# Softmax attention on one core: layernorm inside the phase by chunks, first projections in four banks, rotation on two engines

## The edit

The separate layernorm phase ahead of softmax attention is dropped (the entry 4 leaves NORMED_APART). Inside the attention phase, statistics, scaling and transposes go by chunks of four tiles; the inverse standard deviation is a power on GpSimd instead of a square root on ScalarE and a reciprocal on VectorE. The high and low parts are made from the transposed PSUM bank, and xT is copied after. The first batch's four q and k projections each get one of the four score banks, k first (UNITS is reordered for all pairs). GpSimd finishes the rotation of the two k units, VectorE that of the two q units, the second of these after the first step's row maxima. The second v projection and the second batch's two chunks come after the first step's scores. The first two steps wait for the rotations they read.

```diff
-    UNITS = [(kk, kind) for kk in range(2) for kind in range(2)]
-    NU, NV = len(UNITS), 2
+    UNITS = [(0, 1), (1, 1), (1, 0), (0, 0)]
+    NU, NV, ON_POOL = len(UNITS), 2, 2
...
+            def invert_std(c):
+                at = slice(TPC * c, TPC * c + TPC)
+                pool.wait_ge(moments_done, TPC * (c + 1))
+                pool.tensor_scalar(var_eps[:, at], moments[:, at, 1], LN_EPS, None, ALU.add).then_inc(var_done, 1)
+                pool.wait_ge(var_done, c + 2)
+                pool.tensor_tensor(rstd[:, at], var_eps[:, at], power[:, :], ALU.pow).then_inc(rstd_done, 1)
...
+            invert_std(0)
+            invert_std(1)
             split_qk(0)
+            invert_std(2)
+            invert_std(3)
             pool.wait_ge(s.tables_loaded, 16)
-            for u in range(NU):
-                rope(0, 0, u, u)
+            for u in range(ON_POOL):
+                rope(0, 0, u, None)
...
+                bank = projected[:, :]
                 if kind == "rope":
+                    if isinstance(half, int) and half == 0:
+                        bank = score[:, 512 * number:512 * number + 512]
...
-                if n % PHASE == 0:
-                    pe.wait_ge(rope_done, p * (2 * NU) + (b * NU + NU))
+                first = isinstance(p, int) and p == 0 and b == 0
+                if first and n == 0:
+                    pe.wait_ge(first_swapped, NU)
+                    pe.wait_ge(rope_done, ON_POOL)
+                    pe.wait_ge(first_roped, 1)
+                elif first and n == 1:
+                    pe.wait_ge(first_roped, 2)
+                elif n % PHASE < 2 and not first:
+                    pe.wait_ge(rope_done, on_pool(p * 2 + b, NU - 2 + n % PHASE))
...
+            def turn_input(c):
+                if c >= 2:
+                    pe.wait_ge(xT_done, c - 1)
+                for t in tiles(c):
+                    pe.wait_ge(normed_done, t + 1)
+                    mm = pe.transpose(turned[:, c % 2, P * (t % TPC):P * (t % TPC) + P], s.normed[:, t, :], s.ident[:, :])
+                mm.then_inc(x_turned, 1)
+
+            turn_input(0)
+            turn_input(1)
             for u in range(NU):
-                project(0, 0, "rope", u, u, 0)
-            for g in range(NV):
-                project(0, 0, "v", g, NU + g, 0)
+                project(0, 0, "rope", u, None, 0)
+            project(0, 0, "v", 0, None, 0)
...
                     if p is not None:
                         scores(p, n)
+                    if isinstance(p, int) and p == 0 and n == 0:
+                        project(0, 0, "v", 1, 1, 0)
+                        turn_input(2)
+                        turn_input(3)
...
+            def round_input(c):
+                act.wait_ge(x_turned, c + 1)
+                copy(x_hi[:, c, :], turned[:, c % 2, :]).then_inc(x_rounded, 1)
+
+            def keep_input(c):
+                act.wait_ge(x_split, c + 1)
+                copy(token_chunk(s.xT, c), turned[:, c % 2, :]).then_inc(xT_done, 1)
...
+            round_input(0)
+            round_input(1)
+            keep_input(0)
+            keep_input(1)
+            copy_v(0, 0, 0)
+            copy_v(0, 0, 1)
...
                         exp(p, n, 0)
...
+                    if opening:
+                        round_input(2)
...
                         exp(p, n, 1)
+                    if opening:
+                        keep_input(2)
+                        round_input(3)
+                        keep_input(3)
...
+            def first_swap(u):
...
+                dve.wait_ge(proj_done, u + 1)
+                dve.tensor_tensor(with_cos, bank, s.rope[:, 2 * kind, 512 * kk:512 * kk + 512], ALU.mult)
+                dve.stream_shuffle(with_sin, bank, HALVES_SWAPPED).then_inc(first_swapped, 1)
+
+            def first_rope(u):
...
+                dve.tensor_tensor(with_sin, with_sin, s.rope[:, 2 * kind + 1, at], ALU.mult).then_inc(first_step, 1)
+                dve.wait_ge(first_step, u - ON_POOL + 1)
+                dve.tensor_tensor((q, k)[kind][:, 0, at], with_cos, with_sin, ALU.add).then_inc(first_roped, 1)
+
+            x_stats(0)
+            x_stats(1)
+            x_stats(2)
+            norm(0)
+            norm(1)
+            low_input(0)
+            x_stats(3)
+            low_input(1)
             dve.wait_ge(s.tables_loaded, 16)
             for u in range(NU):
-                if u < 2:
-                    low_input(u)
-                rope(0, u)
-            for c in range(2, NC):
-                low_input(c)
+                first_swap(u)
+            first_rope(2)
+            norm(2)
+            norm(3)
...
                             row_max(p, n, heads)
+                    if isinstance(p, int) and p == 0 and n == 0:
+                        first_rope(3)
+                        low_input(2)
+                        low_input(3)
...
-NORMED_APART = (1, 4)
+NORMED_APART = (1,)
```

More of the change, by code:

```diff
@@ L934, in softmax_attention_phase @@
         x_hi, x_lo = sb("x_hi", [P, NC, 512], F32R), sb("x_lo", [P, NC, 512], F32R)
+        stats, moments = sb("stats", [P, NT, 6]), sb("moments", [P, NT, 2])
+        var_eps, rstd, power, spare = sb("var_eps", [P, NT]), sb("rstd", [P, NT]), sb("power", [P, TPC]), sb("spare", [P, 1])
         q, k = sb("q", [P, B, T]), sb("k", [P, B, T])
@@ L950, in softmax_attention_phase @@
         rope_step, rope_done = sem("rope_step"), sem("rope_done")
+        stats_done, moments_done, var_done, rstd_done = sem("stats_done"), sem("moments_done"), sem("var_done"), sem("rstd_done")
+        normed_done, x_turned, xT_done = sem("normed_done"), sem("x_turned"), sem("xT_done")
+        first_swapped, first_step, first_roped = sem("first_swapped"), sem("first_step"), sem("first_roped")
         score_done, max_done, exp_done = sem("score_done"), sem("max_done"), sem("exp_done")
@@ L969, in jobs_before, with tiles, on_pool @@
         def jobs_before(p, n):
-            return p * N + (NJ - 2 + n) if not (isinstance(p, int) and p == 0 and n < PHASE) else NJ + n
+            return p * N + (NV - 2 + n) if not (isinstance(p, int) and p == 0 and n < PHASE) else NV + n
+        def tiles(c):
+            return range(TPC * c, TPC * c + TPC)
+        def on_pool(half, u):
+            return u + 1 if isinstance(half, int) and half == 0 else half * NU + (u + 1 - (NU - ON_POOL))
         def half_of(p, n):
@@ L1007, in before_job @@
             return jobs_before(p, n)
-        LAST_JOBS = PAIRS * N + NJ - 2 - NJ
+        LAST_JOBS = PAIRS * N + NV - 2 - NJ
         @block.sync
@@ L1050, in _ @@
                 pool.sem_inc(semaphore, free_at)
+            pool.memset(power[:, :], -0.5).then_inc(var_done, 1)
             pool.memset(zeros[:, :, :], 0.0).then_inc(w_rounded, 1)
             pool.wait_ge(w_rounded, 1)
+            def invert_std(c):
[4 more added lines that the diff above has]
+                pool.tensor_tensor(rstd[:, at], var_eps[:, at], power[:, :], ALU.pow).then_inc(rstd_done, 1)
             def split_qk(p):
@@ L1063, in rope @@
                 at = slice(512 * kk, 512 * kk + 512)
-                pool.wait_ge(projection_copied, jobs + 1)
+                if jobs is None:
+                    pool.wait_ge(first_swapped, u + 1)
+                else:
+                    pool.wait_ge(projection_copied, jobs + 1)
                 pool.tensor_tensor(by_sin[:, u % 2, :], by_sin[:, u % 2, :], s.rope[:, 2 * kind + 1, at], ALU.mult)\
                     .then_inc(rope_step, 1)
-                pool.wait_ge(rope_step, half * NU + (u + 1))
+                pool.wait_ge(rope_step, on_pool(half, u))
                 pool.tensor_tensor((q, k)[kind][:, b, at], by_cos[:, u % 2, :], by_sin[:, u % 2, :], ALU.add)\
@@ L1090, in project @@
                     pe.wait_ge(v_loaded, pair * 16 + 16)
-                if not (isinstance(jobs, int) and jobs == 0):
+                if jobs is not None:
                     pe.wait_ge(projection_copied, jobs)
+                bank = projected[:, :]
                 if kind == "rope":
+                    if isinstance(half, int) and half == 0:
+                        bank = score[:, 512 * number:512 * number + 512]
                     kk, which = UNITS[number]
@@ L1097, in project @@
                     for number, (w, x) in enumerate(((w_hi, x_hi), (w_hi, x_lo), (w_lo, x_hi))):
-                        mm = pe.matmul(projected[:, :], w[:, which, :], x[:, 2 * b + kk, :], start=(number == 0),
+                        mm = pe.matmul(bank, w[:, which, :], x[:, 2 * b + kk, :], start=(number == 0),
                                        stop=(number == 2))
@@ L1101, in project @@
                 else:
+                    if isinstance(half, int) and half < 2:
+                        pe.wait_ge(xT_done, 2 * b + number + 1)
                     for j in range(TPC):
@@ L1131, in turn @@
             def turn(p, n, of_head):
+                if isinstance(p, int) and p == 0 and n == 0:
+                    pe.wait_ge(xT_done, NC)
```

(46 more changed lines are left out.)

## What the kernel has to compute

```python
x = x + _L1_attn_ref(_layernorm(x, axis=-1), L1_attn_W_qkv, L1_attn_W_o)
...
qkv = jnp.einsum('bsm,qhdm->bqhsd', x, W_qkv)
...
qk_rot = qk * cos + _rotate_half(qk) * sin
...
scores = jnp.where(causal, -jnp.inf, scores) / sqrt(DK)
attn = jax.nn.softmax(scores, axis=-1)
out = jnp.einsum('bhqk,bhkd->bhqd', attn, V)
```

## Where the time went without the edit

| what | us |
|---|---|
| time, median of 3 runs | 1456.59 |
| the profiled execution's own time | 1462.4 |
| its span in the profile | 1460.4 |
| TensorE busy in the span | 1271.5 (87%) |
| VectorE busy | 1024.2 (70%) |
| ScalarE busy | 789.5 (54%) |
| GpSimd busy | 454.0 (31%) |
| last update of x by the phase before, start | 555.29 |
| last xT copy of the layernorm phase, start | 566.09 |
| first projection: first matmul to VectorE's first read | 570.71 to 572.40 |
| starts of the four first q and k projections | 570.71, 573.84, 576.93, 580.03 |
| one power on GpSimd for four tiles' variances (128x4) | 1.04 |

### Its profile

How to read it: one execution, slowest core, us unless ns; L and a number is a source line. 1 busy time by engine, 2 the same in 40 slices (tenths; PEclk the granted TensorE clock), 3 DMA queues, 4 the chain that set the end, 5 groups by cost and what they waited for, 6 DMA issues and landing times. The chain is left out here.

```text
span 1460.4 us, 29034 instructions
## 1 busy us (share of the span) xinstructions
PE 1271.5 (87%) x9600; PEld 940.4 (64%) x9600; DVE 1024.2 (70%) x2104; ACT 789.5 (54%) x1640; POOL 454.0 (31%) x465
## 2 busy tenths in 40 slices
PE   3776389787999995899999999999999986899998
PEld 2633346475777773566777777777777765677776
DVE  4745757567799996566666666666666655699997
ACT  2434235254777782455455555545554543777775
POOL 1224433143344432323222222223232201244441
PEclk9988669888999996899999999999999998999999
DMA  4000000000333320000000000000000000133332
GB/s 156 1 0 1 0 2 2 1 1 8 107 114 124 120 72 22 6 2 5 5 1 7 0 7 0 7 0 7 0 5 2 2 3 1 46 111 131 113 108 65
DMA packets 18489, 49.89 MB, mean 34 GB/s; under 512 B 2515, under 2 KB 9043, under 8 KB 14419
## 3 DMA queue, kind: packets, MB, share of 16 engines
q1 hardware_dynamic: 18420, 49.01, 10.0%
HBM read 47.67 MB, written 1.33 MB: 34 GB/s over the span
## 5 line engine op out<-in xcount | busy, mean ns | idle before, releaser
L1230 ACT ACTIVATE layer_prob<-layer_score,layer_neg_max 128x1024 f32<-128x1024 f32 (+7 forms) x256 | 189.3, 742 | 273.4 <-DVE layer_neg_max L1292 155.1
L1065 POOL TENSOR_TENSOR layer_by_sin<-layer_by_sin,rope 128x512 f32<-128x512 f32 x64 | 82.6, 1290 | 412.8 <-DVE layer_by_sin L1276 412.7
L1207 DVE COPY layer_probT<-layer_turned 128x384 f32<-128x384 f32 (+1 forms) x192 | 93.3, 486 | 156.1 <-PE layer_turned L1139 155.0
L1669 ACT ACTIVATE layer_h<-layer_up,raw 128x512 f32<-128x512 f32 x272 | 184.2, 681 | 29.6 <-PE layer_up L1555 18.7
L1139 PE MATMUL layer_turned<-ident,layer_prob 128*128 128x128 f32 x1152 | 177.4, 282 | 25.0 <-ACT layer_probT L1212 25.0
L1699 DVE TENSOR_TENSOR layer_gated<-layer_h,layer_gate 128x512 f32<-128x512 f32 x210 | 175.0, 844 | 14.9 <-DMA layer_gate<-layer_gate_rows 11.3
L1709 DVE TENSOR_TENSOR layer_h_lo<-layer_gated,layer_h_hi 128x512 fp32r<-128x512 f32 x210 | 170.8, 814 | 0.0
L1139 PEld LDWEIGHTS layer_turned<-ident,layer_prob 128*128 128x128 f32 x1152 | 126.0, 141 | 66.9 <-ACT layer_probT L1212 29.2
L1157 PE MATMUL layer_out<-layer_probT,layer_v 128*64 128x128 f32 x2304 | 155.1, 279 | 12.1 <-ACT layer_probT L1212 7.7
L1647 ACT ACTIVATE layer_h_hi<-layer_gated 128x512 fp32r<-128x512 f32 x210 | 131.9, 629 | 61.4 <-DVE layer_gated L1699 58.4
L1120 PE MATMUL layer_score<-layer_k,layer_q 64*128 64x512 f32 (+3 forms) x768 | 161.4, 525 | 2.2 <-ACT layer_prob L1230 2.2
(11 more groups left out here) (241 smaller groups left out, 2410.2 us busy)
## 6 DMA issues: line engine op xcount, KB each, us to landing
layer_gate<-layer_gate_rows SPq DMA_DIRECT2D x30, 1024.0 KB, 4.7
raw<-in_experts SPq DMA_DIRECT2D x34, 257.0 KB, 2.7
rope<-in_rope SPq DMA_DIRECT2D x1, 2048.0 KB, 8.1
layer_w_in<-in_attn_in SPq DMA_DIRECT2D x8, 128.0 KB, 2.0
out<-x SPq DMA_DIRECT2D x1, 1024.0 KB, 5.1
layer_w_in<-in_attn_in SPq DMA_DIRECT2D x8, 64.0 KB, 1.8
layer_w_out<-in_attn_out SPq DMA_DIRECT2D x8, 64.0 KB, 1.8
maa_w<-in_maa_w SPq DMA_DIRECT2D x1, 320.0 KB, 7.9
```

The costliest lines, as they stand in the source:

```text
L1230: act.activation(prob[:, n % NPROB, head, 0:P * (i + 1)], score[:, at:at + P * (i + 1)], ACT.Exp, bias=neg_max[:, n, head:head + 1], accum ...
L1669: act.activation(h[:, u % RING, :], up[:, u % RING, :], ACT.Gelu, bias=raw[:, parity, u % 2:u % 2 + 1])\
```

## On the chip

Run time went down by 0.76%.

The changed kernel took 1447.75 us (median of 6 runs, 1443.24 to 1450.12) against 1456.23 us for the kernel before (6 runs, 1455.46 to 1461.1): the medians lie 8.5 us apart. The ratio recorded for the runs, which isn't that of the two medians, is 0.9924 with a 95% interval of 0.9901 to 0.9946: of 1456.23 us that is 11.1 us less, between 7.9 and 14.4, which takes in the 8.5. The profiled execution took 1447.73 us, its span was 1446.0 us (1460.4 before, in an execution of 1462.4 us that was slower than each of the six timed runs).

A forecast was written before the change was run, and what follows sets the result against it. No engine was taken as full; a chain of handovers bounds the opening. First scores 16 us earlier, about 4 us given back, third step 11.7 us earlier, lasting to the end: 1444.9 us predicted, between 1440 and 1450.

The forecast's parts named there:

- third step: Start of the third attention step's scores, counted from the first statistics: put at 30.2 us where it stood at 41.9.
- the 11.7 us forecast from the opening: Predicted gain at the third step's scores, 30.2 us instead of 41.9, taken to last to the kernel's end.
- first scores: First score matmul of attention, from the start of the statistics: near 15.5 us instead of 31.7, 16 us earlier.
- the sum: Predicted times of the opening's new order, from the start of the statistics to the third step's scores at 30.2 us.
- given back: Second v projection, two chunk transposes, second q rotation and second batch's splits between steps 0 and 1: about 4 us.
- first low part: Opening: statistics, scaling, transpose, rounding and low part make the first split ready at 6.1 us.
- the last of the four multiply-and-shuffle pairs: VectorE's four pairs in the opening (0.69 and 0.72 us) run from 7.9 to 13.8 us.
- GpSimd's rotations: Two rotations in the opening, two operations of 1.27 us each, end at 14.7 us.
- VectorE's first: VectorE's own rotation in the opening, before the first scores, ends at 15.3 us.
- the way to a slower kernel: New gaps keep TensorE at 1.2 GHz some 25 us longer, costing about 12 us; slower had chance 0.03.
- the single bank: Removed from the opening's chain: it makes each next projection wait for VectorE's multiply and shuffle; no size of its own.
- VectorE's two rotations: Added to the opening's chain: VectorE rotates two of the four units; its own rotation ends at 15.3 us.

## Afterwards

### Why the prediction was right

**The main cause.** The kernel became faster because the layernorm no longer stands as a closed phase ahead of the attention phase: four tiles at a time go through statistics, scaling, transposes and splits, with the attention weights loaded and split meanwhile. The first projection starts 7.1 us after the first statistics instead of 14.4, and the scores of the first pair's third step 29.7 us after them instead of 41.9, a gain of 12.2 us. With the layernorm alone put back as a phase of its own, the third step started at 39.6: 9.9 of these 12.2 us were gone, of which 1.7 are a lower TensorE clock in that execution. Its whole time, 1457.4 us as the median of 10 runs, is 0.9977 of the kernel before (0.9959 to 0.9994), apart from the changed kernel's 0.9924 (0.9901 to 0.9946). With only the chunked layernorm and the late second batch left of the change, the third step started at 32.9: 9.0 of them stayed. The measured gain of the whole kernel, 11.1 us by the ratio with 7.9 to 14.4 as its interval (8.5 by the medians), is of the size of the 12.2 us.

**The time.** Predicted were 1444.9 us, between 1440 and 1450; measured 1447.75 as the median and a ratio of 0.9924 to the kernel before, where the 11.7 us forecast from the opening make 0.9920. The forecast holds, and by the mechanism it named. That it fits so closely is in part luck: the first scores came 1.2 us late, 1.7 us less than the sum had was given back behind them, and about 2 us of the 12.2 came from TensorE's clock, which the sum left out.

**The sum, term by term.** From the first statistics: first low part 6.1 us predicted, 7.0 measured; second 7.9 and 8.6; projections ended near 12 and at 12.0; the last of the four multiply-and-shuffle pairs at 13.8 and 14.2; GpSimd's rotations at 14.7 and 15.9, VectorE's first at 15.3 and 16.5; first scores at 15.5 and 16.7; third step at 30.2 and 29.7.

**Where sizes were off.** The two engines were costed as if each ran alone. VectorE's scaling of eight tiles took 3.22 us instead of the 2.1 that half of the old 4.20 makes: two of the eight ran beside GpSimd's split of the weights. Their maximum was 904 ns, the median of the line 334. VectorE's addition at the end of its rotation took 1.64 us instead of 0.69, beside an addition on GpSimd that took 1.62 instead of 1.27. Of the first, 0.4 us was left when the last shuffle ended; with the second, the first scores came 1.2 us late. The line of the scalings (min/median/max ns) in the changed kernel:

```profile
L1396 DVE TENSOR_SCALAR normed<-x,layer_moments,layer_rstd x16: 316/334/904, 559.9 to 575.0; 128x128 f32<-128x128 f32 x16
```

The Trainium skill, in "SBUF — State Buffer", section "Who interferes with whom", states that VectorE shares a pair of ports with GpSimd: a VectorE operation with two inputs in SBUF contends with a GpSimd instruction that reads SBUF, and where VectorE uses both pairs, as a tensor_scalar can, whichever issues second blocks for the other's whole instruction. The trace agrees: with all four rotations on GpSimd, in operations of 1.26 and 1.27 us, single scalings (tensor_scalar) took up to 1.43 us, where the median of the line is 0.34.

**What was given back.** I put it at about 4 us between the first scores and the third step (4.5 by the sum). It was 2.8 (13.0 us against 10.2 before), by part of what was named. The second v projection's copy stands ahead of ScalarE's first exponential, and behind that exponential stand the second batch's rounding, low part and projection, which the second step's scores wait for. The transposes and VectorE's second rotation, named too, were done in time: the transposes ended at 579.16, ahead of the rounding at 579.90, and VectorE was free 0.17 us before it could start the low part.

**The clock.** It was named only as the way to a slower kernel. It went the other way: TensorE, less idle in the shorter opening, was granted 0.77, 0.81 and 0.85 of its full 2.4 GHz in the three stretches of 15 us, where the kernel before had 0.62, 0.50 and 0.63. With unused matmuls that brought both kernels to 0.77 and 1.00 in the first two stretches, the change still moved the first scores by 12.1 us (15.0 without them) and the third step by 10.0 (12.2). So about a fifth of the gain, estimated from one profile of each, is the clock; it is not the main cause. The Trainium skill, in "TensorE: Matmul & The Clock Gate", section "What's actually happening", states that the slow level is the default and that activity lifts it; the trace agrees, 0.50 rising to 1.00 in the second stretch of the kernel before when only unused matmuls were added.

**What the prediction listed without weights.** It named the single bank beside the layernorm as removed from the chain, and VectorE's two rotations as added. At the first scores (16.7 us) one score bank instead of four cost 4.3 us, all four rotations on GpSimd 1.5, both together 3.0. So the banks bring 1.5 us by themselves, and VectorE's rotations gain only together with them. At the third step the same three kernels are 2.8, 3.3 and 3.2 us late, but there TensorE's granted clock differed (0.90, 0.62 and 0.76 in the stretch before it, 0.79 in the changed kernel), so these three can't be weighed against each other; none of them lies apart from the changed kernel by its whole time.

**What stays open.** The late second batch and the order k first were not tried alone, so their share of the 9.0 us that stay with the chunked layernorm isn't known. In the six pairs after the opening the changed kernel took 1.0 us less (470.8 against 471.8). The five other kernels with the new order of units took 470.9 to 471.1, the one with the layernorm put back among them, which points to that order; it was not tried alone. No run shows what decides the clock that one execution of the opening is granted.

### What to carry to other kernels

At the seam of two phases look at the chain that fills the pipeline, not at busy shares: chunking the phase ahead, so that the next one's first input is ready early and its weights are loaded meanwhile, won far more here (9 of 12.2 us at the third step) than the extra banks and the moved rotation (about 3). Work put off until after the first step is not free: what stands ahead of the second step in an engine's order is paid there, here 2.8 of 15.0 us. When work is moved to an idle engine, cost it beside what the others do at that moment, and read the opening from its own start, since the work ahead of it moved by up to 6.3 us between profiles; and set TensorE's granted clock beside every such reading: it was worth 1.7 us between two profiles here.

### What the runs showed of the hardware

Two kernels that do the same work up to there ran the same matmul, the last of the third projection, in 0.39 us (the changed kernel) and in 0.63 us (the changed kernel with all four rotations on GpSimd), 10.9 and 11.0 us behind the first statistics. So the work done so far doesn't alone decide which of its two levels TensorE is granted.

Unused matmuls in an opening full of waits shortened it to the third step, by 4.2 us in the kernel before and 2.0 us in the changed one, in one profile of each, though they add work. In the changed kernel's whole time the gain isn't clear of the noise (0.9881 with 0.9852 to 0.9911, against 0.9924 with 0.9901 to 0.9946).

In the kernel before the unused matmuls made the whole time 1488.66 us, 1.8% longer. Behind the second to the sixth pair, each return to the head of the loop of pairs cost about 6 us: the step from one pair's last row maximum to the next pair's first took 11.5 to 12.1 us, five times, instead of 5.4. TensorE sat idle there for 2.69 us with nothing to wait for that the profile shows, and again inside the first scores. The page's queues show what else differs, first in this kernel:

```profile
q8 instruction: 86, 1.41, 0.4%
```

The kernel before has 40 such packets with 0.66 MB, and the changed kernel with its unused matmuls 41 with 0.67. One packet of code landed within the 8 us around that return, and none in the same place of the kernel before, so code loaded again at the loop's head is the likely reason; no run isolated it. The Trainium skill, in "Runtime: NRT & Kernel Launch", section "Instruction fetch mechanics", states that code comes in 16 KiB blocks and that after a taken branch to code that isn't held execution waits until that code is fetched. The 16.4 KB per packet here (1.41 MB by 86) agree with the first; the idle 2.69 us fit the second, which no run isolated.
